# Token weights loaded first, attention weights loaded one by one, and overlapping key features in the feed-forward stage

## The edit

Three things are changed.

1. The six token weights are loaded before all patches but the first item's.
2. Each attention weight waits for a further two items of the tokenizer. The identity and the constant -0.5 go ahead of them under a semaphore of their own. The tables are made from item 71 instead of 34, after the first group is turned, and the first keys' biases come from item 83 every 1.5 items, where they came from item 74 every 2.
3. In the feed-forward stage the keys and queries are made as two overlapping sets of 128 features (0 to 127 and 64 to 191) instead of two of 96. Heads 0 to 7 are taken from the first, 8 to 11 from the second.

```diff
         weights(0)
         load(0)
-        weights(1)
-        weights(2)
-        load(1)
-        weights(3)
-        weights(4)
-        load(2)
-        weights(5)
+        for t in range(1, KT):
+            weights(t)
         sp.dma_start(bias, ...)
-        for n in range(3, len(items)):
+        for n in range(1, len(items)):
             load(n)
             between(n)
...
-    pool.wait_ge(w_ready, 1)
+    pool.dma_start(w["ident"], io["ident"]).then_inc(fixed_loaded, 16)
+    pool.dma_start(w["mhalf"], io["mhalf"]).then_inc(fixed_loaded, 16)
     for dst, src in (...):
+        pool.wait_ge(tok_psum, 18 + 2 * n)
         pool.dma_start(dst, src).then_inc(aw_loaded, 16)
         n += 1
...
         if n == 0:
             pe.wait_ge(aw_loaded, 16 * N_EARLY)
+            pe.wait_ge(xT_ok, GROUP)
...
-    H_AT, T_AT, LN_AT, X_AT, K_AT = 32, 34, 46, 62, 74
+    H_AT, T_AT, LN_AT, X_AT, K_AT = 32, 71, 46, 62, 83
+    def first_keys(n):
+        j = -(-(n - K_AT) * 2 // 3)
+        return j if 0 <= j < JOBS and K_AT + 3 * j // 2 == n else None
...
-                t, left = divmod(n - K_AT - 13, 8)
+                t, left = divmod(n - K_AT - 10, 6)
...
                 if g == 0 and i == 0:
-                    pe.wait_ge(tables.tv_done, 6)
+                    pe.wait_ge(fixed_loaded, 32)
...
-            for t3, part in enumerate(((0,), (0, 1), (1,))):
+            for t3, f in enumerate((0, 0, 1)):
                 o = psum[0:QT, L0 if t3 < 2 else L1, ...]
-                for k in part:
-                    h = HQ * (t3 - k)
-                    t = mm(o, qblk[:, k, h:h + HQ, :], kT[r][:, k], start=(k == part[0]), stop=(k == part[-1]))
+                t = mm(o, qblk[:, HQ * t3:HQ * (t3 + 1), :], kT[r][:, f], start=True, stop=True)
...
-                o = psum[0:HF, KB, f * NT:(f + 1) * NT]
-                mm(o, W["Wk"][0:HF, 0, f * HF:(f + 1) * HF], nT[r][0:HF, 0], start=True, stop=False)
+                o = psum[:, KB, f * NT:(f + 1) * NT]
+                mm(o, W["Wk"][0:HF, 0, 64 * f:64 * f + 128], nT[r][0:HF, 0], start=True, stop=False)
...
-                mm(o, W["Wq"][0:HF, 0, f * HF:(f + 1) * HF], nsel[r][0:HF, 0, 0:TOPK], start=True, stop=False)
+                mm(o, W["Wq"][0:HF, 0, 64 * f:64 * f + 128], nsel[r][0:HF, 0, 0:TOPK], start=True, stop=False)
...
-            q = psum[0:HF, SB, QA:QA + 64].rearrange("p (k o j) -> p k o j", k=2, o=1)[:, :, :, 0:TOPK]
-            v.tensor_tensor(qblk, q.broadcast_to([HF, 2, 2 * HQ, TOPK]), ...)
+            for f, heads, own in ((0, slice(0, 2 * HQ), own_q), (1, slice(2 * HQ, H1), own_q[:, HQ:])):
+                t = v.tensor_tensor(qblk[:, heads], q.broadcast_to([128, n, TOPK]), ...)
```

More of the change, by code:

```diff
@@ L285, in weight_sources, with load_attention_weights @@
     return heads[0:DH1], heads[DH1:], tables[0:DH1], tables[DH1:], pv_sb, g1row
-N_EARLY = 22
-def load_attention_weights(pool, io, w, arena, aw_loaded, w_ready):
-    pool.wait_ge(w_ready, 1)
+N_EARLY = 20
+def load_attention_weights(pool, io, w, arena, fixed_loaded, aw_loaded, tok_psum):
     wq_d, proj_d, tabk, tabv, _, g1row = weight_sources(arena)
+    pool.dma_start(w["ident"], io["ident"]).then_inc(fixed_loaded, 16)
+    pool.dma_start(w["mhalf"], io["mhalf"]).then_inc(fixed_loaded, 16)
     n = 0
@@ L301, in load_attention_weights @@
                      (w["proj"], io["proj_p"]), (w["projb_lo"], io["projb"][0:LO, :]),
-                     (w["projb_hi"], io["projb"][LO:D, :]), (w["ident"], io["ident"]),
-                     (w["mhalf"], io["mhalf"]),
+                     (w["projb_hi"], io["projb"][LO:D, :]),
                      (w["wr"], io["Wr"].partition_broadcast(128)), (g1row, io["g1"].partition_broadcast(128))):
+        pool.wait_ge(tok_psum, 18 + 2 * n)
         pool.dma_start(dst, src).then_inc(aw_loaded, 16)
@@ L318, with attention_weights @@
 Tables = namedtuple("Tables", "JOBS SCALES tensor scalar vector_scale vector_table vector_class tk_done tv_done pv_stored")
-def attention_weights(nc, ctx, io, w, arena, psum, pv_rows, aw_loaded):
+def attention_weights(nc, ctx, io, w, arena, psum, pv_rows, aw_loaded, xT_ok):
     sem = lambda n: ctx.enter_context(nc.semaphore(n))
@@ L398, in attention_weights, with attention @@
     return Tables(KEYS + VALUES, 4, tensor, scalar, vector_scale, vector_table, vector_class, tk_done, tv_done, pv_stored)
-def attention(nc, ctx, io, w, arena, psum, pv_rows, hA, h_in, h2, kb_rows, sum_rows, router_d, ranks_d, z_rows, rank_d, aw_loaded, tok, tables, ffn, nimg):
+def attention(nc, ctx, io, w, arena, psum, pv_rows, hA, h_in, h2, kb_rows, sum_rows, router_d, ranks_d, z_rows, rank_d, fixed_loaded, aw_loaded, xT_ok, tok, tables, ffn, nimg):
     NG = nimg // GROUP
@@ L411, in attention @@
     stats, moments, var_eps, rstd_ok, xhat_ok = (sem(n) for n in ("stats", "moments", "var_eps", "rstd", "xhat"))
-    xT_psum, xT_ok = sem("xT_psum"), sem("xT_ok")
+    xT_psum = sem("xT_psum")
     kb_psum, kb_ok, kb_stored = sem("kb_psum"), sem("kb_ok"), [sem("kb_stored_a"), sem("kb_stored_b")]
@@ L768, in x_bias @@
                     pe.wait_ge(tables.tk_done, 12)
+                    pe.wait_ge(tables.tv_done, 6)
                 side, hs, last, gs = KB[j]
@@ L936, in between @@
                     x_in(0, n - X_AT)
-                if n >= K_AT and (n - K_AT) % 2 == 0 and (n - K_AT) // 2 < JOBS:
-                    x_bias(0, (n - K_AT) // 2)
+                if first_keys(n) is not None:
+                    x_bias(0, first_keys(n))
             tok.tensor(pe, between)
@@ L1059, in between @@
                     take_xT(0, n - X_AT)
-                if n >= K_AT and (n - K_AT) % 2 == 0 and (n - K_AT) // 2 < JOBS:
-                    take_bias(0, (n - K_AT) // 2)
+                if first_keys(n) is not None:
+                    take_bias(0, first_keys(n))
             tok.scalar(act, between)
@@ L1128, in sort_sums @@
                                       ap_in[:, :, 1:].rearrange("p t (j g) -> p t g j", g=SIDE)).then_inc(ap_ok, 1)
-            load_attention_weights(pool, io, w, arena, aw_loaded, tok.w_ready)
+            load_attention_weights(pool, io, w, arena, fixed_loaded, aw_loaded, tok.tok_psum)
+            pool.wait_ge(fixed_loaded, 32)
             norm(0)
@@ L1524, in feed_forward @@
     slot_of = take(1)
-    own = take(4 * HQ + H1)[0:HF]
-    own_q = own[:, 0:4 * HQ].rearrange("p (k h) -> p k h", k=2)
-    own_v = own[:, 4 * HQ:]
+    own_q, own_v = take(2 * HQ), take(H1)[0:HF]
     mhalf = take(2)[0:TC]
@@ L1541, in feed_forward @@
     ve, rs = take(2)[0:TC], take(2)[0:TC]
-    nT, kT, vv = ring(KA, NT), ring(HF, NT), ring(TC, D)
+    nT, kT, vv = ring(KA, NT), ring(128, NT), ring(TC, D)
     n2T = halves(KB1, NT)
@@ L1547, in feed_forward @@
     nsel = ring(KA, TOPK + 1)
-    qblk = take(4 * HQ * TOPK)[0:HF].rearrange("p (k h j) -> p k h j", k=2, h=2 * HQ)
+    qblk = take(H1 * TOPK).rearrange("p (h j) -> p h j", h=H1)
     nmax, esum, einv = take(3)[0:QT], take(3)[0:QT], take(3)[0:QT]
@@ L1574, in feed_forward @@
     mm, tr = nc.tensor.matmul, nc.tensor.transpose
-    VECTORS = 15
+    VECTORS = 16
     WEIGHTS = 7 + 1
@@ L1601, in load_weight @@
         vectors += [(bf1row, rows(io["bf1"])), (slots, io["slots"]),
-                    (slot_of, io["slot_of"]), (own, io["own"]), (bf2, io["bf2"].partition_broadcast(128))]
+                    (slot_of, io["slot_of"]), (own_q, io["own_q"]), (own_v, io["own_v"]), (bf2, io["bf2"].partition_broadcast(128))]
         assert len(weights) == WEIGHTS and len(vectors) == VECTORS
@@ L1778, in a_keys @@
             for f in range(2):
-                o = psum[0:HF, KB, f * NT:(f + 1) * NT]
-                mm(o, W["Wk"][0:HF, 0, f * HF:(f + 1) * HF], nT[r][0:HF, 0], start=True, stop=False)
-                t = mm(o, W["Wk"][:, 1, f * HF:(f + 1) * HF], nT[r][:, 1], start=False, stop=True)
+                o = psum[:, KB, f * NT:(f + 1) * NT]
+                mm(o, W["Wk"][0:HF, 0, 64 * f:64 * f + 128], nT[r][0:HF, 0], start=True, stop=False)
+                t = mm(o, W["Wk"][:, 1, 64 * f:64 * f + 128], nT[r][:, 1], start=False, stop=True)
             t.then_inc(a_k_ps, 1)
@@ L1811, in a_query @@
             for f in range(2):
-                o = psum[0:HF, SB, QA + 32 * f:QA + 32 * f + TOPK]
-                mm(o, W["Wq"][0:HF, 0, f * HF:(f + 1) * HF], nsel[r][0:HF, 0, 0:TOPK], start=True, stop=False)
-                t = mm(o, W["Wq"][:, 1, f * HF:(f + 1) * HF], nsel[r][:, 1, 0:TOPK], start=False, stop=True)
+                o = psum[:, SB, QA + 32 * f:QA + 32 * f + TOPK]
+                mm(o, W["Wq"][0:HF, 0, 64 * f:64 * f + 128], nsel[r][0:HF, 0, 0:TOPK], start=True, stop=False)
+                t = mm(o, W["Wq"][:, 1, 64 * f:64 * f + 128], nsel[r][:, 1, 0:TOPK], start=False, stop=True)
             t.then_inc(a_q_ps, 1)
@@ L1900, in a_take_k @@
             after(act, b_log, i - 1)
-            cp(kT[r], psum[0:HF, KB, 0:2 * NT].rearrange("p (f n) -> p f n", f=2)).then_inc(a_k, 1)
```

(23 more changed lines are left out.)

## The program it belongs to

```python
def tok(images, W, b):              # 196 tokens per image, D = 192
    x = concat([images] + 4 shifted copies).patches(16, 16)   # 64 x 196 x 3840
    return x @ W + b
def attn(x):                        # 12 heads of 64, biases of 30-row tables
    q, k, v = split(x @ qkv_w.T)
    a = softmax((q @ k.T + q . r_p_k) * 64 ** -0.5)
    return (a @ v + a . r_p_v) @ proj_w.T + proj_b
def ffn(h):                         # 12 heads of 16
    normed = ln(h); scores = sigmoid(normed @ Wr + br)
    idx = the 29 tokens of lowest score (15%)
    q, kk, v = normed @ Wq + bq, normed @ Wk + bk, normed @ Wv + bv
    attn_out = softmax(q @ kk.T / 4) @ v @ Wo + bo
    mix_out = (normed + scores * pooled) @ Wm + bm
    h = h + where(idx, attn_out, mix_out)
    return h + gelu(ln2(h) @ W1 + bf1) @ W2 + bf2
h = tok(x); h = h + attn(layernorm(h)); h = h + ffn(layernorm(h))
```

## The kernel as it stood

| what | value |
|---|---|
| time, median of 3 runs | 4187.66 us (4186.77 to 4192.99) |
| profiled execution, its own time / span | 4191.1 / 4189.3 us |
| PE busy (share of the span) | 4121.2 us (98%) |
| PEld busy | 3920.2 us (94%) |
| DVE busy | 2372.8 us (57%) |
| ACT busy | 2078.9 us (50%) |
| POOL busy | 1099.3 us (26%) |
| chain that ended last, share of PE | 94% |
| mean DMA rate over the span | 52 GB/s |

### Its profile

The page is one execution under the profiler, slowest core; times in us unless marked ns, Lnnn a source line. Parts: engine busy times, 40 slices in busy tenths (PEclk is TensorE's granted clock), DMA queues, the critical chain, the costliest instruction groups (busy, mean ns, idle before and its releaser), DMA issues.

```text
span 4189.3 us, 87079 instructions
## 1 busy us (share of the span) xinstructions
PE 4121.2 (98%) x30428; PEld 3920.2 (94%) x30428; DVE 2372.8 (57%) x7283; ACT 2078.9 (50%) x6762; POOL 1099.3 (26%) x1434
## 2 busy tenths in 40 slices
PE   7999999999999999999999999999999999999999
PEld 6899999999999999999999999999899999999999
DVE  4216545656655665664665665567655555555554
ACT  0116655655555465565555555555334444444443
POOL 1003222232232232223223223223223222222222
PEclk8999999999999999999999999999999999999999
DMA  7762121112112012112111211112211111111110
GB/s 219 200 175 58 36 50 30 39 41 48 34 36 58 19 44 51 28 48 51 30 37 39 51 32 39 44 21 59 53 36 39 39 39 39 39 39 38 38 37 25
DMA packets 255420, 217.80 MB, mean 52 GB/s; under 512 B 58655, under 2 KB 241609, under 8 KB 254806
## 3 DMA queue, kind: packets, MB, share of 16 engines
q1 hardware_dynamic: 237556, 195.77, 19.4%
q10 hardware_dynamic: 16128, 11.42, 0.9%
q0 software_dynamic: 1312, 5.04, 0.4%
HBM read 143.56 MB, written 68.57 MB: 51 GB/s over the span
## 4 chain that ended last, share of the span: by engine, by line
PE 94%; DMA 2%; ACT 2%; DVE 1%; issue 1%; SPq 0%; POOL 0%; ACTq 0%; DVEq 0%; POOLq 0%
PE banks L888 12%; PE banks L919 11%; PE banks L928 6%; PE banks L1841 6%; PE banks L897 6%; PE banks L152 5%; PE banks L874 5%; PE banks L774 4%; PE banks L1771 3%; PE banks L1772 3%; PE banks L870 3%; PE banks L871 3%; PE banks L809 2%; PE banks L811 2%; PE banks L1736 2%; PE banks L872 2%
## 5 line engine op out<-in xcount | busy, mean ns | idle before, releaser
L1134 POOL TENSOR_TENSOR arena<-arena 98x392 f32<-98x392 f32 x768 | 646.0, 841 | 2043.5 <-DVE arena L1206 2043.5
L1027 ACT ACTIVATE arena<-banks,arena 98x196 f32<-98x196 f32 x1536 | 637.9, 421 | 645.3 <-DVE arena L1201 641.4
L888 PE MATMUL banks<-arena 96*98 96x196 f32 x3072 | 662.6, 338 | 3.8 <-DMA arena<-bias_rows 3.7
L919 PE MATMUL banks<-arena 98*96 98x196 f32 x3072 | 636.0, 329 | 0.9 <-DVE arena L1211 0.9
L1201 DVE TENSOR_REDUCE arena<-banks 98x2 f32<-98x392 f32 x768 | 425.6, 554 | 277.9 <-PE banks L888 276.1
L888 PEld LDWEIGHTS banks<-arena 96*98 96x98 f32 x3072 | 454.9, 164 | 52.2 <-issue 5.9
L919 PEld LDWEIGHTS banks<-arena 98*96 98x96 f32 x3072 | 440.9, 163 | 5.6 <-DVE arena L1211 1.4
L1211 DVE COPY arena<-banks 98x392 f32<-98x392 f32 x768 | 426.8, 556 | 1.7 <-PE banks L897 1.7
L897 PE MATMUL banks<-sb_ident,arena 98*98 98x98 f32 x3072 | 386.2, 247 | 4.2 <-POOL arena L1134 2.2
L1188 DVE COPY arena<-banks 64x196 f32<-64x196 f32 x384 | 135.5, 353 | 429.0 <-PE banks L876 428.5
L897 PEld LDWEIGHTS banks<-sb_ident,arena 98*98 98x98 f32 x3072 | 325.5, 127 | 36.9 <-POOL arena L1134 6.2
(11 more groups left out here) (248 smaller groups left out, 8745.5 us busy)
## 6 DMA issues: line engine op xcount, KB each, us to landing
arena<-in_xI SPq DMA_DIRECT2D x72, 384.0 KB, 3.9
bias_rows<-arena SPq DMA_DIRECT2D x32, 588.0 KB, 4.1
arena<-bias_rows SPq DMA_DIRECT2D x256, 73.5 KB, 2.6
sum_rows<-arena SPq DMA_DIRECT2D x256, 73.5 KB, 2.5
arena<-sum_rows SPq DMA_DIRECT2D x128, 147.0 KB, 2.5
arena<-h_attended SPq DMA_DIRECT2D x128, 147.0 KB
arena<-h_by_class SPq DMA_DIRECT2D x210, 72.0 KB
arena<-router_slots SPq DMA_DIRECT2D x64, 196.0 KB, 3.5
```

The lines of the kernel that those rows point to most:

```text
L888: t = mm(psum[0:TC, L0 + k % 2, c * NT:(c + 1) * NT], qx[0:KQ, h, c * TC:(c + 1) * TC], kx[0:KQ, h, :], start=True, stop=True)
L919: t = mm(psum[0:KQ, bank_of(pair_use(u)), (k % 2) * NT:(k % 2 + 1) * NT], vx[0:TC, kc, k % H1, :], pT[0:TC, k % 2, kc, :], start=(kc == 0) ...
L1027: e = nc.scalar.activation(prob[0:TC, k % 3, c, :], psum[0:TC, L0 + k % 2, c * NT:(c + 1) * NT], ACT.Exp, bias=nmax[0:TC, k % 3, c:c + 1], ...
L1134: tt(pr, pr, prec[0:TC, k % 3].rearrange("p (c o) -> p c o", o=1).broadcast_to([TC, 2, NT]), ALU.mult).then_inc(prob_ok, 1)
```

## A guess before measuring

TensorE was taken to bound both places, never idling in feed-forward and waiting for sums and transfers in the tokenizer. 4187.7 less 9 (feed-forward) and 13 (tokenizer) gave 4166 us, range 4148 to 4182.

## Timing with the edit

Change in run time: -0.56%.

The changed kernel takes 4165.91 us (median of 4 runs, 4165.52 to 4166.55), against 4188.81 us for the kernel before on the same chip. The ratio is 0.9944, 95% interval 0.9927 to 0.9961: some 23 us faster (16 to 31). The profiled executions span 4164.7 and 4189.3 us.

The account below looks back on a forecast made before the run.

Parts of the forecast that it names:

- One logits matmul less per image, 0.33 us: Feed-forward stage: the middle four heads' logits take one matmul instead of two, so 0.33 us goes per image.
- Wider keys free, wider queries at 0.1 to 0.2 us per image: Feed-forward stage: key matmuls of 128 features cost nothing more; query matmuls, paced by weight load, cost 0.1 to 0.2 us per image.
- Net 9 us in the feed-forward stage: Feed-forward stage: a net gain of 0.13 to 0.2 us per image, times 64 images, about 9 us.
- The burst holds up patches and stores, 15 us: Tokenizer, 51 to 70 us: the burst of attention weights delays patches and stores; removing it gains 15 us.
- 5 us given back by the spread loads: Tokenizer: spread loads meet those of the first group's rows on busy DMA engines, a loss of 5 us.
- 3 us from token weights loaded first: Tokenizer, first item: with token weights ahead, no chunk waits for patches between them, a gain of 3 us.
- the tokenizer's 13 us: Tokenizer: the net gain forecast from token weights first, the burst removed and the spread loads' give-back, 13 us.

## Looking back

### Why the prediction was right, and where it was not

The forecast was 4166 us and the time is 4165.91 us, 23 us below the kernel before; the two profiled executions differ by 24.6 us. The main cause is the one that was forecast. Of the 24.6 us 14.8 come from the tokenizer, above all because the attention weights no longer arrive in one burst: with the burst put back alone the kernel took 4175.4 us, 9.5 us more. Another 9.6 us come from the feed-forward stage, whose step went from 17.68 to 17.53 us for each of 64 images.

- **One logits matmul less per image, 0.33 us: right.** Four took 1.33 us, three take 1.00 us.
- **Wider keys free, wider queries at 0.1 to 0.2 us per image: right.** The key matmuls of 196 columns kept their pitch of 0.33 us. The four query matmuls of 29 columns went from 0.63 to 0.81 us. With only the queries widened, the kernel took 4202.1 us for 4189.1. The Trainium skill, "TensorE: Matmul & The Clock Gate", section "LDWEIGHTS (loading the stationary operand)", has the load's time go with its columns; the trace agrees, 0.17 to 0.22 us apart for 96 to 128 columns. The load's own records grow by less, from 0.163 to 0.190 us.
- **Net 9 us in the feed-forward stage: right.** The step went from 17.68 to 17.53 us, times 64 images 9.6 us, since TensorE has no gap there. The overlapping features alone took 4179.5 us, 10 us less. The working was loose: 0.33 less 0.1 to 0.2 is 0.13 to 0.23 us and not 0.13 to 0.2, which makes 8 to 15 us, and the 9 took its low end.
- **The burst holds up patches and stores, 15 us: right.** Edge patches took 17.5 us to land and take 6.0, and TensorE waited 8.84 us for them. From the last chunk of the first item to the first corner item (the 27th of 108 items) it was 72.66 us and is 58.44, so the removal is 14.2 us. With the burst put back it was 72.55 us again.
- **5 us given back by the spread loads: right in size, hidden in the sum.** From the first corner item to attention's first projection the changed kernel takes 209.9 us, and 204.2 us with the burst put back: 5.7 us for the loads that now share the DMA engines with patches and the first group's rows. From 100 to 140 us those engines show a share of 1.08 and 1.02, and 0.93 and 0.95 with the burst put back.
- **3 us from token weights loaded first: too large, the weakest step.** It assumed that all three waits of 1.5 us between chunks of the first item would shrink. Two shrink to 0.5 us, so that from the second chunk to the last it is 6.0 us for 8.0 in every trace; the wait before the second chunk does not. The last chunk started 1.3 us earlier (16.20 us for 17.50), and the two pairs of kernels that differ in this order alone give 1.1 and 2.8 us. The order alone moved the total by 0.5 us, within an interval that can't tell 3 us from none.
- **Left out of the sum: 5.0 us behind the corner items, from the later tables and keys.** With the burst in both, the kernel before took 209.2 us from the first corner item to the first projection and the changed kernel 204.2. In the kernel before, a store of 558 KB at 143.6 us holds back rows and patches, and TensorE idles 6.0 us and runs one item at 3.60 us for the usual 2.2. The store later in the program makes the same wait on VectorE (9.21 us), but TensorE loses only 2.2 us there. Moving that store alone moved the stall and saved nothing (4191.9 us for 4188.7), so the gain needs the rest of the new plan too; the closer first keys are the likely reason, not a shown one.

So from the tokenizer's 13 us go 1.7 that the start didn't give, 0.8 of the burst and 0.7 more that the spread loads take back, and 5.0 come on top that were not foreseen: 14.8 us as measured. That the forecast hit the total to a tenth of a microsecond is luck: errors of opposite sign met.

### What to carry to other kernels

A burst of transfers that nobody needs yet is paid by the streams beside it: look at the median time to landing of the small periodic transfers, which about tripled here (6.0 to 17.5 us for edge patches, 3.6 to 10.9 for stored rows), not at the burst itself. Where TensorE never idles, a matmul dropped is worth its pitch (0.33 us here). Before a weight is made wider, look at the columns streamed against it: from 96 to 128 features it was free against 196 columns and cost 0.05 us a matmul against 29. When loads are spread out, ask in which stretch they land and what already runs there: here 14 us won became 8 or 9, and 5 more came from moving other work as well.

### What the runs showed of the hardware

A single store can hold back the transfers behind it while the DMA engines as a whole are almost idle. In the kernel before, the table store (62 rows of 9216 bytes) is issued at 143.6 us, and between 152 and 165 us TensorE waits for patches and VectorE for its stored rows. The busy times by stretch (PE, PEld, DVE, ACT, POOL, with clock, DMA share and GB/s last), and the DMA queues from 155 to 159 us (packets, MB, share of 16 engines):

```profile
151.00:155.00 4.00, 1.53 (x10) 1.23 (x8) 1.38 (x5) 0.00 (x0) 0.00 (x0) 1.00 0.75 217
155.00:159.00 4.00, 2.59 (x10) 2.59 (x11) 0.00 (x0) 0.00 (x0) 0.00 (x0) 0.76 0.13 51
```

```profile
q10 hardware_dynamic: 17, 0.16, 9.8%
q1 hardware_dynamic: 17, 0.05, 2.9%
```

From 155 to 159 us the 16 engines are 13% busy and move 51 GB/s. That is what two busy engines of 16 would show (2/16 = 0.125). The 17 packets of ScalarE's queue (q10) are of the size of the store's rows, about 9 KB, and the 17 of SyncE's queue (q1) are patches of about 3 KB: as many of one as of the other, as if the two engines took them in turn. That each patch waits for its share on those two engines is an inference from these counts; the view doesn't name the engines. The Trainium skill, "DMA: Bandwidth & Descriptors", section "Why a DMA increments its semaphore by 16 and not by 1", says that a transfer runs on the largest number of engines up to 16 that divides its outer sizes: for 62 rows that is 2, and the trace agrees. Another shape of that store was not tried.
